# Ten shared units ahead of the expert slots, ranks from the logits, and a new order of the last additions

**Profile.** How to read it: one execution, slowest core, us unless ns; L and a number is a source line. 1 busy time by engine, 2 the same in 40 slices (tenths; PEclk the granted TensorE clock), 3 DMA queues, 4 the chain that set the end, 5 groups by cost and what they waited for, 6 DMA issues and landing times. The chain is left out here.

```text
span 651.7 us, 8905 instructions
## 1 busy us (share of the span) xinstructions
PE 483.0 (74%) x2520; PEld 322.7 (50%) x2520; DVE 450.0 (69%) x1092; ACT 208.5 (32%) x444; POOL 149.0 (23%) x155
## 2 busy tenths in 40 slices
PE   3347798899889836877741479654798799999990
PEld 2131433443434323655530265313654799999960
DVE  5789596886869868889868746597587354455444
ACT  1211334233344302221200146364222355545520
POOL 3345100000010101121222000002101676765320
PEclk9965599999999957767855559856599999999995
DMA  6679200000000000000000000000970111111033
GB/s 198 60 143 219 49 2 3 2 0 3 0 9 4 1 0 2 0 0 0 1 1 0 0 1 2 1 1 0 286 231 5 45 48 44 48 41 35 23 94 103
DMA packets 34742, 27.74 MB, mean 43 GB/s; under 512 B 11213, under 2 KB 30232, under 8 KB 34582
## 3 DMA queue, kind: packets, MB, share of 16 engines
q1 hardware_dynamic: 31957, 22.63, 14.4%
q0 software_dynamic: 2752, 4.73, 2.7%
HBM read 20.91 MB, written 6.70 MB: 42 GB/s over the span
## 5 line engine op out<-in xcount | busy, mean ns | idle before, releaser
L803 ACT ACTIVATE attend_probs<-attend_ps_s 128x512 f32<-128x512 f32 x80 | 47.1, 595 | 70.2 <-PE attend_ps_s L667 57.9
L907 DVE SCALAR_TENSOR_TENSOR attend_probs<-attend_probs,attend_ps_l 128x512 f32<-128x512 f32 x70 | 47.8, 683 | 29.8 <-PE attend_ps_l L680 23.9
L690 PE MATMUL attend_ps_o<-attend_probs,attend_v_own 128*128 128x512 f32 x128 | 66.6, 601 | 0.3 <-DVE attend_probs L907 0.2
L2021 DVE TENSOR_TENSOR experts_hT<-experts_sg,experts_ps_u 128x512 f32<-128x512 f32 x39 | 26.8, 688 | 56.3 <-ACT experts_sg L1855 56.3
L1784 PE MATMUL experts_ps_g<-experts_xT,experts_c 128*128 128x128 f32 x312 | 60.5, 276 | 2.9 <-DVE experts_c L2014 1.6
L1785 PE MATMUL experts_ps_u<-experts_xT,experts_c 128*128 128x128 f32 x312 | 60.3, 275 | 0.0
L862 DVE TENSOR_REDUCE attend_top<-attend_ps_p 128x2 f32<-128x308 f32 x112 | 50.7, 476 | 2.4 <-PE attend_ps_p L651 1.2
L1682 POOL DMA_INDIRECT experts_x_in<-normal_tokens,experts_x_at x39 | 38.0, 975 | 54.1 <-DVE experts_x_at L2008 42.5
L1784 PEld LDWEIGHTS experts_ps_g<-experts_xT,experts_c 128*128 128x128 f32 x312 | 47.3, 192 | 3.4 <-issue 1.8
L1687 POOL DMA_INDIRECT outputs_by_rank<-experts_y_sb,experts_y_at x39 | 39.2, 1005 | 36.2 <-ACT experts_y_sb L1860 21.3
L1785 PEld LDWEIGHTS experts_ps_u<-experts_xT,experts_c 128*128 128x128 f32 x312 | 47.4, 192 | 0.0
(11 more groups left out here) (377 smaller groups left out, 1021.3 us busy)
## 6 DMA issues: line engine op xcount, KB each, us to landing
experts_w<-in_L_ffn_w_e SPq DMA_DIRECT2D x2, 2048.0 KB, 12.1
att_qs<-q_pieces SPq DMA_DIRECT2D x24, 128.0 KB, 7.8
experts_w<-in_L_ffn_w_e SPq DMA_DIRECT2D x8, 256.0 KB, 5.9
experts_back<-outputs_by_rank SPq DMA_DIRECT2D x8, 256.0 KB, 5.0
q_pieces<-project_qp SPq DMA_DIRECT2D x4, 384.0 KB, 6.0
att_sel_f<-in_c_sel SPq DMA_DIRECT2D x1, 1280.0 KB, 5.7
all_x_res<-in_x SPq DMA_DIRECT2D x4, 256.0 KB, 3.4
normal_tokens<-experts_xn SPq DMA_DIRECT2D x4, 256.0 KB, 3.5
```

Of the source, the lines that this page charges most:

```text
L690: nc.tensor.matmul(ps_o[:, half, :], v, probs[:, c % W, :], start=(c % TH == 0), stop=(c % TH == TH - 1)).then_inc(probs_used, 1)
L803: nc.scalar.activation(probs[:, c % W, :], ps_s[:, c % 2, :], ACT.Exp).then_inc(probs_ready, 1)
L907: nc.vector.scalar_tensor_tensor(probs[:, c % W, :], probs[:, c % W, :], 1.0, floor_bank(c, following), ALU.min, ALU.max).then_inc(probs_c ...
```

**Old kernel.**

- median of 3 runs: 653.77 us (653.02 to 654.18)
- the profiled execution: 653.92 us, span 651.7 us
- busy: PE, DVE, ACT, POOL: 483.0, 450.0, 208.5, 149.0 us
- granted TensorE clock, mean: 0.827
- stretch 470 to 486 us: PE, DVE busy, clock: 16.00, 13.82 us, 0.86
- stretch 486 to 510 us: PE, DVE busy, clock: 21.04, 14.32 us, 1.00
- slots, 516 to 622 us: PE, DVE busy, clock: 106.00, 50.82 us, 1.00
- 622 to 640 us: PE, DVE busy, clock: 12.74, 8.82 us, 0.96
- 640 to 652 us: PE, DVE busy, clock: 0.00, 4.53 us, 0.50
- VectorE first reads the logits: 470.33 us
- VectorE begins the comparisons that rank: 472.25 us
- the gather's indices are written: 501.68 to 501.86 us
- first `widen`, last `narrow` ends: 511.47, 625.67 us

**Computes.**

```python
x = x + attention(layernorm(x))          # earlier stages, not touched
x = x + fp4_feed_forward(layernorm(x))
x = x + bitnet_attention(layernorm(x))
# the stage that the change is in: T = 2048 tokens, D = 128, E = 8 experts, F = 512, K = 2
logits = flat @ gate_W.T
probs = softmax(logits)
top_v, top_i = top_k(probs, K)
gates[t, top_i] = top_v
out_e = (silu(flat @ w1_e) * (flat @ w3_e)) @ w2_e          # per expert
routed = einsum('te,etd->td', gates, out_e)
shared = sum over 8 of (silu(h @ w1_s) * (h @ w3_s)) @ w2_s / 8
x = x + 0.5 * shared + 0.5 * routed
```

**Patch.** The ranks are made from a copy of the logits (`lg_s`) instead of the probabilities. The subtraction of the maximum stands behind the ranks, and the sum, reciprocal, product and gates behind the tenth shared unit. `EARLY` now counts units: ten units and two products stand ahead of the slots, six units and two products behind. The positions of the shared units in VectorE's chain move by one or two steps. Behind the slots the first ranked rows are added between the units; the last batch adds its ranked rows first and its shared rows last. Some semaphores are taken from an outer scope.

```diff
-    EARLY = B - 1
+    EARLY = 10
     xn, xnT = sb("xn", [P, TILES, D]), sb("xnT", [P, B, S])
...
     w1, w3, w2 = sb("w1", [P, E + 1, F1]), sb("w3", [P, E + 1, F1]), sb("w2", [P, E + 1, F1])
-    pr, beat, rank = sb("pr", [P, TILES, E]), sb("beat", [P, TILES, E, E]), sb("rank", [P, TILES, E])
+    lg_s, pr, beat, rank = sb("lg_s", [P, TILES, E]), sb("pr", [P, TILES, E]), sb("beat", [P, TILES, E, E]), sb("rank", [P, TILES, E])
     tot, gates = sb("tot", [P, TILES]), sb("gates", [P, TOP, TILES])
     tri, tri_b, ones_b = sb("tri", [P, P]), sb("tri_b", [P, P], BF16), sb("ones_b", [P, P], BF16)
     steps = sb("steps", [P, STEPS])
...
     tile_in, y_out = [sem(f"tile_in{r}") for r in range(RX)], [sem(f"y_out{r}") for r in range(RX)]
     t_psum, t_ready, c1_ready, c3_ready, c2_ready, g_psum, silu_ready, h_ready, y_psum, y_copied = (
         sem(n) for n in ("t_psum", "t_ready", "c1_ready", "c3_ready", "c2_ready", "g_psum", "silu_ready", "h_ready", "y_psum", "y_copied"))
-    y_free = sem("y_free")
+    y_free, routed_last = sem("y_free"), sem("routed_last")
     back_in, out_ready, out_done = [sem(f"back_in{b}") for b in range(B)], sem("out_ready"), sem("out_done")
     LOOPS = (SLOTS - 2) // RX
     CHUNK = PICKS // 4
+
+    def bank_of(u):
+
+        return (u + u // EARLY) % 2
     with nc.Block() as block:
         @block.sync
...
             def shared_in(u):
                 b, c = divmod(u, FT)
-                k = (u + b // EARLY) % 2
-                if b < EARLY and u >= 2:
-                    pe.wait_ge(hs_ready, u - 1)
-                if b == EARLY and c < 2:
-                    pe.wait_ge(h_ready, SLOTS - 1 + c)
-                if b == EARLY and c >= 2:
+                k = bank_of(u)
+                if EARLY <= u < EARLY + 2:
+                    pe.wait_ge(h_ready, SLOTS - 1 + u - EARLY)
+                elif u >= 2:
                     pe.wait_ge(hs_ready, u - 1)
...
             pe.wait_ge(s_in, 48)
-            for u in range(EARLY * FT):
+            for u in range(EARLY):
                 shared_in(u)
                 if u == 2:
                     count()
-                if u == 2 * FT + 1:
+                if u == FT:
+                    shared_out(0)
+                if u == 2 * FT:
+                    shared_out(1)
                     name()
-                if u % FT == 0 and u:
-                    shared_out(u // FT - 1)
             def turn(i, s, r):
                 pe.wait_ge(tile_in[r], i * 16 + 16)
...
             pe.sem_inc(y_copied, 2)
             pe.sem_inc(y_psum, 1)
-            shared_out(EARLY - 1)
-            pe.wait_ge(ys_used, EARLY - 1)
+            pe.wait_ge(ys_used, 2)
             turn(0, 0, 0)
+            pe.wait_ge(hs_ready, EARLY)
             widen(0, 0)
-            pe.wait_ge(ys_used, EARLY)
             turn(0, 1, 1)
             with pe.Fori(0, LOOPS) as i:
                 for r in range(RX):
...
                 if s + 1 < SLOTS:
                     widen(s + 1, (s + 1) % RX)
                 if s + 1 == SLOTS:
-                    shared_in(EARLY * FT)
+                    shared_in(EARLY)
                 narrow(s, s % RX)
-            for u in range(EARLY * FT + 1, B * FT):
+            pe.wait_ge(t_ready, SLOTS)
+            for u in range(EARLY + 1, B * FT):
                 shared_in(u)
-
-            pe.wait_ge(t_ready, SLOTS)
-            shared_out(EARLY)
+                if u == 3 * FT:
+                    shared_out(2)
+            shared_out(3)
         @block.scalar
         def _(act):
...
             def shared(u):
                 act.wait_ge(gs_psum, u + 1)
-                if u >= 2:
+                if EARLY <= u < EARLY + 2:
+                    act.wait_ge(h_ready, SLOTS - 2 + u - EARLY)
+                elif u >= 2:
                     act.wait_ge(hs_ready, u - 1)
-                nc.scalar.activation(sg[:, u % 2, :], ps_g[:, (u + u // (EARLY * FT)) % 2, :], ACT.Silu).then_inc(silus_ready, 1)
-
-            for u in range(EARLY * FT):
+                nc.scalar.activation(sg[:, u % 2, :], ps_g[:, bank_of(u), :], ACT.Silu).then_inc(silus_ready, 1)
+
+            for u in range(EARLY):
                 shared(u)
             def fetch(e, s, r):
...
             act.wait_ge(w_in, (2 + E) * 16)
             act.wait_ge(expert_ready, 1)
-            act.wait_ge(hs_ready, EARLY * FT)
+            act.wait_ge(hs_ready, EARLY)
             for s in range(3):
                 fetch(bass.ds(act.value_load(expert_i[0:1, s:s + 1], min_val=0, max_val=E - 1), 1), s, s)
                 if s == 0:
...
             for s in range(LOOPS * RX + 1, SLOTS):
                 silu(s, s % RX)
                 leave(s - 1, (s - 1) % RX)
+            shared(EARLY)
             leave(SLOTS - 1, (SLOTS - 1) % RX)
-            act.wait_ge(h_ready, SLOTS)
-            for u in range(EARLY * FT, B * FT):
+            for u in range(EARLY + 1, B * FT):
                 shared(u)
         @block.vector
...
             step(nc.vector.tensor_copy(pick_no[:], pick_f))
             v.wait_ge(blanked, 3)
             v.wait_ge(l_psum, 1)
-            step(nc.vector.tensor_reduce(tot[:], lg, AX.X, ALU.max))
+            step(nc.vector.tensor_copy(lg_s[:], lg))
             settle()
             def spread(x):
...
             def shared(u):
                 v.wait_ge(silus_ready, u + 1)
                 b, c = divmod(u, FT)
-                nc.vector.tensor_tensor(hS[:, b % 2, c, :], sg[:, u % 2, :], ps_u[:, (u + b // EARLY) % 2, :], ALU.mult).then_inc(hs_ready, 1)
-
-            def add(b):
+                nc.vector.tensor_tensor(hS[:, b % 2, c, :], sg[:, u % 2, :], ps_u[:, bank_of(u), :], ALU.mult).then_inc(hs_ready, 1)
+
+            def add(b, done=ys_used):
                 v.wait_ge(ys_psum, b + 1)
                 for n in range(b * NT, (b + 1) * NT):
                     last = nc.vector.scalar_tensor_tensor(x_res[:, n, :], ps_x[:, b % 2, n % NT * D:(n % NT + 1) * D], 0.5 / NS, x_res[:, n, :], ALU.mult, ALU.add)
-                last.then_inc(ys_used, 1)
-
-            nc.vector.tensor_tensor(pr[:], lg, spread(tot[:]), ALU.subtract).then_inc(pr_ready, 1)
-            v.wait_ge(e_ready, 1)
-            step(nc.vector.tensor_reduce(tot[:], pr[:], AX.X, ALU.add))
-            settle()
-            step(nc.vector.reciprocal(tot[:], tot[:]))
-            settle()
-            step(nc.vector.tensor_tensor(pr[:], pr[:], spread(tot[:]), ALU.mult))
-            settle()
+                last.then_inc(done, 1)
             for e in range(E):
                 for lo, hi, op in ((0, e, ALU.is_gt), (e + 1, E, ALU.is_ge)):
                     if lo < hi:
-                        step(nc.vector.tensor_tensor(beat[:, :, lo:hi, e], pr[:, :, e:e + 1].broadcast_to([P, TILES, hi - lo]), pr[:, :, lo:hi], op))
-            shared(0)
+                        step(nc.vector.tensor_tensor(beat[:, :, lo:hi, e], lg_s[:, :, e:e + 1].broadcast_to([P, TILES, hi - lo]), lg_s[:, :, lo:hi], op))
             settle()
...
             nc.vector.tensor_scalar(chosen[:, 0:TILES, :], rank[:], TOP - 0.5, None, ALU.is_lt).then_inc(chosen_ready, 1)
-            shared(1)
             for k in range(TOP):
                 step(nc.vector.tensor_scalar(is_k[:, k], rank[:], float(k), None, ALU.is_equal))
-            settle()
-
-            step(nc.vector.scalar_tensor_tensor(picked[:], is_k[:], 0.5, pr[:].unsqueeze(1).broadcast_to([P, TOP, TILES, E]), ALU.mult, ALU.mult))
-            settle()
-            step(nc.vector.tensor_reduce(gates[:], picked[:], AX.X, ALU.add))
+            step(nc.vector.tensor_reduce(tot[:], lg_s[:], AX.X, ALU.max))
+            settle()
+            nc.vector.tensor_tensor(pr[:], lg_s[:], spread(tot[:]), ALU.subtract).then_inc(pr_ready, 1)
+            shared(0)
+            shared(1)
+            v.wait_ge(counts_psum, 1)
+
...
+            step(nc.vector.tensor_tensor(place[:], counts[:, 0:TILES, :], base[:].unsqueeze(1).broadcast_to([P, TILES, E]), ALU.add))
             shared(2)
-            v.wait_ge(counts_psum, 1)
-
...
-            step(nc.vector.tensor_tensor(place[:], counts[:, 0:TILES, :], base[:].unsqueeze(1).broadcast_to([P, TILES, E]), ALU.add))
-            settle()
-            shared(3)
+            settle()
             step(nc.vector.tensor_tensor(picked[:], is_k[:], place[:].unsqueeze(1).broadcast_to([P, TOP, TILES, E]), ALU.mult))
             settle()
             step(nc.vector.tensor_reduce(place_k[:].rearrange("p (k n) -> p k n", k=TOP), picked[:], AX.X, ALU.add))
...
             settle()
             step(nc.vector.tensor_copy(slot_b[:], slot_i[:]))
             step(nc.vector.tensor_copy(row_b[:], row_i[:]))
-            shared(4)
-            settle()
+            settle()
+            shared(3)
             step(nc.vector.tensor_tensor(in_slot[:], slot_b[:].unsqueeze(2).broadcast_to([P, PICKS, SLOTS]),
                                          row_no[:, 0:SLOTS].unsqueeze(1).broadcast_to([P, PICKS, SLOTS]), ALU.is_equal))
```

(75 more changed lines are left out.)

**Outcome.** Change in run time: +0.41%.

The changed kernel takes 656.62 us (median of 12 runs, 654.55 to 658.85) where the kernel before takes 653.76 us on the same chip (12 runs, 652.54 to 655.19). The ratio is 1.0041, interval 1.0028 to 1.0054: slower by about 2.7 us, where 1.9 us less was forecast. The profiled execution took 657.37 us, its span is 655.2 us.

What follows compares the result with a forecast made beforehand. Ahead of the slots VectorE's chain, with TensorE behind it, was taken as the bound, and the slots as PE-bound and untouched. 653.8 - 3.4 + 1.0 = 651.4 us; clock risk made it 651.9 us, range 649.6 to 654.2.

Steps and rivals of the forecast that it cites:

- The first SiLU is held, and the counts slip by about 1.5 us: Ahead of the slots: exponential waits for ranks, table load holds first SiLU until about 477.5 us; counts slip about 1.5 us.
- Slot 0 starts 3.4 us earlier: Front of the kernel: with units and one product moved out, slot 0 starts near 508.1 us, 3.4 us earlier.
- The gather's indices: Names behind product 1, ahead of slot 0: indices come near 503.6 us instead of 501.9.
- A stop of about 4 us ahead of slot 0 may cost the clock, priced at 0.5 us: TensorE idles some 4 us before slot 0; a share of the half-clock risk moves 651.4 to 651.9 us.
- The tail costs 1.0 us: Behind the slots: VectorE gets two units and an addition more, ending about 1.0 us later relative to the last slot.
- The clock falls before the final product: Strongest slower way: clock falls in gap of about 2 us, final product takes 7.7 instead of 3.81 us, giving 654.5 us.
- slot 0 might start at half clock: Added to the strongest slower way, at the start of the slots: the time would then exceed 654.5 us.

**Why the prediction was wrong.**

The main cause: the exponential was moved behind the ranks, and ScalarE's queue holds its table load (1.28 us) and the first SiLU behind it. TensorE therefore stops for 2.1 to 2.4 us before the third shared unit, and in one of two executions it then runs that unit at half clock. The counts come 1.7 to 3.3 us later after the logits, and the names, the gathered rows and slot 0 wait for them. TensorE stops again for 3.1 to 3.2 us ahead of slot 0, and the first slot or two run at half clock. So slot 0 starts less early than forecast and the slots take longer.

Moving the softmax alone, with all units still ahead of the slots, made the kernel slower by a ratio of 1.0098 (1.0065 to 1.0130). Putting only the maximum and the subtraction back ahead of the comparisons in the changed kernel brought it from 1.0041 (1.0028 to 1.0054) to 1.000 (0.9982 to 1.0017). Four spare products in the second stop did as much by themselves. A third cost stands beside these: with the products of the names put ahead of the second shared product the ratio was 1.0009 (0.9993 to 1.0025).

The steps of the prediction:

- **The first SiLU is held, and the counts slip by about 1.5 us.** The mechanism was right, the size was right in one execution and less than half in the other. The SiLU itself came 6.4 us after the logits, even sooner than the 7.2 us forecast. The counts were read 12.0 us after the logits instead of 8.7 (3.3 us later) in one execution and 10.4 (1.7 us later) in another. The difference is the clock: in the first the granted clock was 0.50 in 480 to 482 us, after TensorE had stood for 2.09 us, and the third unit took 3.5 us (479.87 to 483.33) instead of 1.8 us (480.40 to 482.23). This fall of the clock was left out of the sum.
- **Slot 0 starts 3.4 us earlier.** This term fails. Counted from the logits it started 0.7 us earlier in one execution and 2.4 us in the other. The gather's indices were forecast 33.3 us after the logits and were written after 35.4 and 33.8 us, since the counts came late. From the indices to slot 0 the forecast had 4.5 us, and both executions took 5.0: the rows reached TensorE after 3.7 us, and the first widening came 1.3 us behind them. The rest of the softmax (1.8 us) cost little here: its last step ended at 511.25 us and the weight copy at 512.37 us, 0.4 us after ScalarE had the rows ready at 511.97 us.
- **A stop of about 4 us ahead of slot 0 may cost the clock, priced at 0.5 us.** It stopped for 3.13 and 3.20 us, and the clock fell both times. The slots took 115.9 and 117.9 us instead of 114.2: 1.7 and 3.7 us. Beside the start of slot 0 this is the term that was sized worst. It was priced as a risk where it was the likely case: in five traces, this kernel's two and three with single edits, TensorE stopped for 3.1 to 3.8 us around the start of slot 0, and behind all five the clock fell. Four spare products in the gap kept the clock at 1.00 and the slots at 114.2 us, and the ratio went from 1.0041 to 1.000.
- **The tail costs 1.0 us.** Close for the pair of traces, 19.6 against 19.0 us, and too low in general. The old tail takes 17.7 to 19.0 us, as the last ranked rows land; in two of three executions with it, it took about 18.0 or less. The new one took 19.6 to 19.8 in all six, because VectorE is busy without a gap from the first ranked rows on (635.47 to 648.02 us). So it costs 0.6 to 2.1 us.
- **The clock falls before the final product.** This was named as the strongest way to end slower, and it did not happen: the gap there was 1.44 us, the product took 3.84 us. The prediction added that slot 0 might start at half clock, which did happen. The same mechanism struck there in both executions and at the third unit in one.

The sum from the logits on: -0.7 at slot 0, +1.7 in the slots, +0.6 in the tail is +1.6 us in one execution; -2.4, +3.7, +0.8 is +2.1 us in the other. The measured 2.7 us is that and a shift ahead of the experts, where no code is changed but the scope of some semaphores. There the logits were read at 469.4 to 473.1 us in nine executions. The scope alone left it at 470.6 us, with a ratio of 1.0009 whose interval touches 1.000, and a kernel without the scope change had 471.8 us. In the traces of the kernel before and the changed one 1.3 us of the shift are the clock's: four matmuls of the first stage (L269) took 1.98 us in the one and 3.62 us in the other, and at 45 us the changed kernel was 1.3 us behind. Whether this belongs to the kernel or to the run is not shown: these matmuls took 3.15 to 3.62 us in all seven traces in which the softmax is moved, in whole or in part, and 1.98 us in both in which it is not. How the remaining 0.6 to 1.1 us of the medians' difference arises is not settled either.

The two stops are separate costs: with the exponential early and the spare products in place, the ratio was 0.9972 (0.9960 to 0.9985), 652.55 us beside 653.82 us. The forecast's 3.4 us at slot 0 were then there and more (4.8 us), the slots took 114.2 us as before, and the tail took its part.

**What to carry to other kernels.**

An operation taken off one engine's chain can still head another engine's queue: before moving it, ask what stands behind its partner there, here a table load and every SiLU. Work moved out of a stretch leaves a gap in the engine that did it; if TensorE then idles some 2 to 4 us with heavy work behind the gap, price the start of that work at half clock, as the likely case and not as a small risk (here behind three of five stops of 2.1 to 2.4 us and five of five of 3.1 to 3.8 us). And what leaves one chain has to enter another: softmax's closing 1.8 us were put between the names and the first weight copy. That cost little while the gathered rows came late, and 2.2 us where the units had stayed in place. The slots behind have idle VectorE time (it was busy for 50.8 of 106 us there), but no run puts the closing steps there.

**What the runs showed of the hardware.**

The clock's moments do not belong to the program alone. In one execution of the changed kernel the stop of 2.09 us was followed by half clock, in another one of 2.36 us at the same place was not. Over the five traces with the exponential late, half clock followed the stops of 2.08, 2.09 and 2.09 us and not those of 2.15 and 2.36 us. The Trainium skill, TensorE: Matmul & The Clock Gate, section "What's actually happening", says that the number of slow matmuls of one kernel changes from run to run, with the phase of the clock's monitor when the kernel starts. The two executions agree that it changes: the first two products of the third unit took 2.07 us in one and 1.12 us in the other. No trace here shows the phase.

The matmuls at 32 us, in code that no kernel changed, ran at full clock in the kernel before and at half clock in the changed one:

```profile
31.97 1.98 PE L269 MATMUL project_ps_x<-project_xnT,project_wq 128*128 128x512 f32 x4
```

```profile
32.37 3.62 PE L269 MATMUL project_ps_x<-project_xnT,project_wq 128*128 128x512 f32 x4
```

Both executions of the changed kernel show 3.62 us, so these two lines do not tell a run's chance from the kernel's own doing.

Runs of one kernel spread by 2.4 to 6.2 us here; how much of that is the clock's is not shown. With 12 runs of each kernel the interval of the ratio was 0.0013 to each side, about 0.9 us, so a difference of 1 us needs a dozen of each at least.

The table load took 1.28 us, and the first SiLU began 0.02 us behind it (478.48 and 478.50 us). The Trainium skill, ScalarE: Activation LUTs, section "What ACT_TABLE_LOAD costs", has the same 1283 ns, and about 1380 ns of draining besides; the latter is not seen in this trace, and the measurement decides.
